# Eight buffers of parts in place of four, and the last store of a batch moved to that batch's end, in the projection of layer 4

## What was changed

The ring of buffers for parts has eight slots and eight semaphores. The store of a batch's fourth block, which stood behind the first `high` of the next batch (and for the last batch at the very end), stands at the end of its own batch, ahead of the normalisation for the batch after next. `move_parts`, shared with the projection of layer 2, now counts for any number of semaphores; for layer 2, which still has four, its waits are the same as before.

```diff
@@ move_parts
         b = g // stacks.groups_per_batch
-        for x in range(4):
-            sp.wait_ge(stored[x], 16 * (b + 1) * (per_batch // 4))
+        for n in range(min(len(stored), per_batch)):
+            x = (b * per_batch + n) % len(stored)
+            sp.wait_ge(stored[x], 16 * (1 + ((b + 1) * per_batch - 1 - x) // len(stored)))
         for to, src in stacks.moves(g):
             sp.dma_start(to, src).then_inc(stacks.filled[g], 16)
-    for x in range(4):
-        sp.wait_ge(stored[x], 16 * BATCH * (per_batch // 4))
+    for sem in stored:
+        sp.wait_ge(sem, 16 * BATCH * per_batch // len(stored))
@@ project_turned (parts[:, n % 4] becomes parts[:, n % SLOTS] throughout)
+    SLOTS = 8
-        parts, rest = s.sb("parts", [P, 4, 3, SEQ], BF16), s.sb("rest", [P, 2, SEQ])
+        parts, rest = s.sb("parts", [P, SLOTS, 3, SEQ], BF16), s.sb("rest", [P, 2, SEQ])
-        stored = [s.sem(f"stored{i}") for i in range(4)]
+        stored = [s.sem(f"stored{i}") for i in range(SLOTS)]
...
                 def high(n):
                     act.wait_ge(rot_ready, n // 2 + 1)
-                    if n >= 4:
-                        act.wait_ge(stored[n % 4], n // 4 * 16)
-                    act.activation(parts[:, n % 4, 0, :], rot[:, n % 4, :], ACT.Copy,
+                    if n >= SLOTS:
+                        act.wait_ge(stored[n % SLOTS], n // SLOTS * 16)
+                    act.activation(parts[:, n % SLOTS, 0, :], rot[:, n % 4, :], ACT.Copy,
                                    scale=SCALE[n % F]).then_inc(high_ready, 1)
...
                         if f >= 2:
                             store(n - 2)
-                        elif f == 0 and b >= 1:
-                            store(n - 1)
                         if f == 2 and b + 1 < BATCH:
                             take_raw(b + 1, 0)
                     mid(F * b + F - 1)
                     store(F * b + F - 2)
                     if b + 1 < BATCH:
                         take_raw(b + 1, 1)
+                    store(F * b + F - 1)
                     if b + 2 < BATCH:
                         normalise(b + 2)
-                store(N - 1)
```

More of the change, by code:

```diff
@@ L429, in remainder @@
                     dve.scalar_tensor_tensor(out=rest[:, n % 2, :], in0=rot[:, n % 4, :], scalar=SCALE[n % F],
-                                             in1=parts[:, n % 4, 0, :], op0=ALU.mult,
+                                             in1=parts[:, n % SLOTS, 0, :], op0=ALU.mult,
                                              op1=ALU.subtract).then_inc(rest_ready, 1)
@@ L434, in low @@
                     dve.wait_ge(mid_ready, n + 1)
-                    dve.tensor_tensor(parts[:, n % 4, 2, :], rest[:, n % 2, :], parts[:, n % 4, 1, :],
+                    dve.tensor_tensor(parts[:, n % SLOTS, 2, :], rest[:, n % 2, :], parts[:, n % SLOTS, 1, :],
                                       ALU.subtract).then_inc(low_ready, 1)
@@ L502, in mid @@
                     act.wait_ge(rest_ready, n + 1)
-                    act.activation(parts[:, n % 4, 1, :], rest[:, n % 2, :], ACT.Copy).then_inc(mid_ready, 1)
+                    act.activation(parts[:, n % SLOTS, 1, :], rest[:, n % 2, :], ACT.Copy).then_inc(mid_ready, 1)
                 def store(n):
                     act.wait_ge(low_ready, n + 1)
-                    act.dma_start(place(n), parts[:, n % 4]).then_inc(stored[n % 4], 16)
+                    act.dma_start(place(n), parts[:, n % SLOTS]).then_inc(stored[n % SLOTS], 16)
                 act.wait_ge(less_ready, 1)
```

## The computation

```python
def _L3_attn_ref(x, Wq, bq, Wk, bk, Wv, bv, Wo, bo):     # 16 heads of 16
    q = (x @ Wq.T + bq).reshape(B, T, H, D)
    k = (x @ Wk.T + bk).reshape(B, T, H, D)
    v = (x @ Wv.T + bv).reshape(B, T, H, D)
    q, k = apply_rope(q, sin, cos), apply_rope(k, sin, cos)
    scores = jnp.einsum('bqhd,bkhd->bhqk', q, k) / math.sqrt(D)
    probs = softmax(where(causal, scores, -inf))
    out = jnp.einsum('bhqk,bkhd->bqhd', probs, v).reshape(B, T, C)
    return out @ Wo.T + bo
h = h + _L3_attn_ref(_layernorm(h), ...)
```

## Baseline

| what | us |
|---|---|
| three runs | 1897.24, 1896.33, 1887.82 (median 1896.33) |
| the profiled execution | 1895.06, span 1892.6 |
| first and last store of parts issued | 1506.2 and about 1572.5 |
| first work of the attention of layer 4 | 1575.96 |
| ScalarE's waits for a free buffer of parts | 17.0, in 2 times |
| store of parts, from issue to landing | 2.5 least, 3.9 median, 16.8 longest |

### One profiled run, no edit

One profiled execution on the slowest core, in us unless ns is written; L12 is line 12 of the kernel. 1 busy time (PEld: TensorE's weight loads), 2 busy tenths in 40 slices (PEclk: granted clock), 3 DMA queues, 4 the chain that ended last, 5 costly groups with the idle time before them and its releaser, 6 DMA issues. The chain is left out here.

```text
span 1892.6 us, 24241 instructions
## 1 busy us (share of the span) xinstructions
PE 1488.6 (79%) x8568; PEld 880.3 (47%) x8568; DVE 1299.8 (69%) x2437; ACT 1025.9 (54%) x1963; POOL 214.7 (11%) x486
## 2 busy tenths in 40 slices
PE   3496558989999998597099979982999766999697
PEld 2364334435555554342074445651566443555365
DVE  5665995568988884748842356658899566774686
ACT  5374893526666665249623256541343452666796
POOL 3000000003333222000000020000000003332000
PEclk9688667979999999799598989995999786999899
DMA  4000002832322210200002000001000182620000
GB/s 104 1 7 15 1 1 93 266 99 70 96 76 70 70 35 2 96 0 1 0 0 78 0 15 1 1 8 39 1 1 1 63 182 67 96 44 2 1 18 28
DMA packets 48716, 82.66 MB, mean 44 GB/s; under 512 B 12285, under 2 KB 35581, under 8 KB 46501
## 3 DMA queue, kind: packets, MB, share of 16 engines
q1 hardware_dynamic: 27764, 58.83, 12.1%
q10 hardware_dynamic: 20064, 20.19, 3.3%
q0 software_dynamic: 768, 2.10, 0.8%
HBM read 59.56 MB, written 21.39 MB: 43 GB/s over the span
## 5 line engine op out<-in xcount | busy, mean ns | idle before, releaser
L936 ACT ACTIVATE l1a_pt<-l1a_st_ps 128x384 f32<-128x384 f32 (+1 forms) x384 | 178.8, 531 | 116.8 <-PE l1a_st_ps L841 115.0
L1010 DVE TENSOR_REDUCE l1a_top<-l1a_s_ps 128x2 f32<-128x768 f32 (+3 forms) x256 | 199.6, 819 | 38.2 <-PE l1a_s_ps L821 36.0
L785 POOL TENSOR_SCALAR_AFFINE_SELECT l1a_pt<-l1a_pt 128x256 f32<-128x256 f32 x256 | 101.4, 410 | 479.6 <-ACT l1a_pt L936 479.6
L936 ACT ACTIVATE l3a_pt<-l3a_st_ps 128x384 f32<-128x384 f32 (+1 forms) x192 | 90.2, 534 | 60.9 <-PE l3a_st_ps L841 59.5
L841 PE MATMUL l1a_st_ps<-l_qs,l_ks 98*128 98x512 bf16 (+3 forms) x512 | 113.7, 303 | 11.2 <-ACT l1a_pt L936 10.1
L815 PE MATMUL l1a_s_ps<-l_ks,l_qs 96*128 96x384 bf16 (+3 forms) x512 | 109.6, 319 | 12.2 <-PEq L207 5.0
L1010 DVE TENSOR_REDUCE l3a_top<-l3a_s_ps 128x2 f32<-128x768 f32 (+3 forms) x128 | 99.5, 820 | 25.6 <-PE l3a_s_ps L821 24.7
L856 PE MATMUL l1a_o_ps<-l1a_pt,l_v 128*32 128x512 f32 (+3 forms) x1024 | 84.5, 449 | 5.1 <-DVE l1a_o L1044 5.1
L1509 DVE CUSTOM_DVE_ANT_0 l2a_probs<-l2a_s_ps,bias_table 128x512 f32<-128x512 f32 (+3 forms) x128 | 56.1, 487 | 38.0 <-PE l2a_s_ps L1381 37.0
L815 PE MATMUL l3a_s_ps<-l_ks,l_qs 96*128 96x384 bf16 (+3 forms) x256 | 55.1, 320 | 26.2 <-PEq L393 22.4
L2492 PE MATMUL f_f_ps<-f_w_down,f_pool_a 128*128 128x256 f32 x96 | 22.8, 400 | 60.5 <-DVE f_pool_a L2309 60.5
(11 more groups left out here) (491 smaller groups left out, 3612.1 us busy)
## 6 DMA issues: line engine op xcount, KB each, us to landing
l_ks<-k SPq DMA_DIRECT2D x192, 64.0 KB, 2.3
l_qs<-q SPq DMA_DIRECT2D x192, 64.0 KB, 2.3
q<-l1p_parts ACTq DMA_DIRECT2D x16, 384.0 KB, 3.3
k<-l1p_parts ACTq DMA_DIRECT2D x16, 384.0 KB, 3.2
l_ks<-k SPq DMA_DIRECT2D x48, 128.0 KB, 5.0
l_qs<-q SPq DMA_DIRECT2D x48, 128.0 KB, 7.3
q<-l3p_parts ACTq DMA_DIRECT2D x8, 384.0 KB, 3.9
k<-l3p_parts ACTq DMA_DIRECT2D x8, 384.0 KB, 4.7
```

The lines of the kernel that those rows point to most:

```text
L785: pool.affine_select(out=tiles, in_=tiles, compare_op=ALU.is_ge, fill=0.0, base=0, pattern=[[0, 2], [1, P]], channel_multiplier=-1).then_i ...
L936: act.activation(pt[:, p % NB, i % 2, lo:hi], st_ps[:, n % 3, 0:hi - lo], ACT.Exp).then_inc(exped, 1)
L1010: ins = dve.tensor_reduce(col[:, :, qb], s_ps[:, slot:slot + 2, lo:hi], AX.X, ALU.max, negate=True)
```

## Expected

The prediction took the projection to be bound by transfers and ScalarE's waits for them: 1896.3 - 7.5 = 1888.8, less another microsecond for free share, likeliest 1888.0 us, between 1881.0 and 1895.0 in 8 cases of 10.

## Timing with the edit

Run time stayed within half a per cent, down by 0.24%.

The change takes 1891.45 us (median of 22 runs) against 1896.26 us before (22 runs): a ratio of 0.9976, 95% interval 0.9965 to 0.9986, that is 4.8 us less. The forecast was 1888.0 us, between 1881.0 and 1895.0. The runs of either kernel spread over more than 11 us, and the execution of the change that was profiled took 1897.65 us (span 1895.3), the longest of the 22. So what follows compares stretches of the traces, counted from the first high part of the projection of layer 4 to the first addition of the attention behind it, and not whole spans. That stretch was 1575.98 - 1503.44 = 72.5 us before.

What follows compares the result with a forecast made beforehand.

Steps and rivals of the forecast that it cites:

- What bounds the place: Projection of layer 4: bound by transfers and ScalarE's waits for them; not all of the 17.0 us of removed waits counts.
- The earlier start: Projection of layer 4: a batch's fourth store moves 8.4 us earlier, the ring's first loads start 7.5 us earlier.
- if the rates stay, the stage ends 7.5 us earlier: End of the layer 4 projection: at unchanged transfer rates it comes 7.5 us earlier, near 1568.5.
- The microsecond taken off for free share that could be filled: Transfer queues: part of the remaining 5 to 11% free share gets filled once no engine waits for a buffer; another microsecond.
- The other way to the end: Early loads and stores crowd each other, stage ends 3 us later, 1899 us; slower by over 0.5% had chance 0.05.
- the attention behind the stage as untouched: Attention after the projection: unchanged, so the stage's 7.5 us come straight off the kernel, 1896.3 to 1888.8.

## Looking back

### Why the prediction was right in direction and too large

The kernel took 1891.45 us, inside the stated range of 1881.0 to 1895.0, and 0.24% less than before; the forecast gave a change within 0.5% a chance of 0.57. It gained 4.8 us where the forecast of 1888.0 gave it 8.3; that the time lies inside the range owes something to the range's 14 us, as one step did not hold. The stage below is the projection of layer 4, from its first high part to the first addition of the attention.

**What bounds the place.** It was said that the projection of layer 4 is bound by transfers there, and that removing 17.0 us of ScalarE's waits for a buffer would not shorten it by 17. That held. With the earlier store of a batch's fourth block and four buffers as before, 10.2 us of such waits remain and the stage takes 67.7 us, against 68.4 and 66.0 us in two traces of the whole change and 72.5 us before. The kernel takes 0.9981 of the time before with the early store alone, 0.9978 with the eight buffers alone and 0.9976 with both, and the three intervals overlap almost entirely. As far as these intervals tell, either part alone gives as much as both and the gains do not add, which fits a limit that both run into. Which of the two gives the 4.8 us can't be told from these runs.

**The earlier start.** It was said that the fourth store of a batch moves 8.4 us and the ring's first loads start 7.5 us earlier. Counted from the first high part they start at 10.2 us in place of 19.1, 8.9 us earlier. That step was right, and a little too careful.

**The step that failed: "if the rates stay, the stage ends 7.5 us earlier".** The rates do not stay. The forecast took the share of 0.89 to 0.95 at some 200 GB/s as a number of bytes that has to get through, so that an earlier start would end as much earlier. The loads that start earlier run alone on idle queues, and there they move 136 GB/s, at a share of 101%; the stores of batch 1, issued from 9 us later, are not served until the loads are nearly through. The last of these stores lands 15.2 us after its issue, and the loads of batch 1, which wait for it, start at 39.1 us in place of 41.5: of 8.9 us, 2.4 are left (2.1 in the second trace). In the kernel before, where the loads start beside stores, later loads that ran almost alone moved 192 GB/s. The other traces divide in the same way: 131 to 136 GB/s in all four with the earlier store and neighbouring rows, 170 GB/s in the two with eight buffers and the store in its old place. Why the pace hangs on how the loads start is not shown. At the end the last four stores, issued early because of the eight buffers, again stand behind loads (1.16 MB of loads and two packets of stores in 8 us). The stage ends 4.1 us earlier in the first trace and 6.5 us in the second, where 7.5 were forecast, and the kernel gains 4.8 us, where 8.3 were forecast. The microsecond taken off for free share that could be filled was wrong as well: the share rose to 1.00 and the bytes per second fell, from 215 to 188 GB/s between 1520 and 1546 us (199 against 197 in the 28 us behind).

**The main cause.** The kernel gains 4.8 us and not 8.3 because the stage ends when the ring loads and the stores behind them have got through, and the loads of the change get through slowly: 8.9 us of head start become 2.4 by the next batch's loads. A load brings 16 rows of 8 KB into 16 neighbouring partitions, and while such loads run alone the 16 transfer engines are occupied throughout (101%) at 136 GB/s. With the 16 rows written to every sixth of 96 partitions instead, all else as in the change, the stores land 4.9 us after their issue at most (15.6 before that edit), the stage falls from 68.4 us (66.0 in a second trace) to 55.9 us, and the kernel takes 0.9929 of the time before, 1883.51 us. With the loads of batch 1 taken out of the stage instead, the last stores land within 3 us, the stage takes 58.6 us and the kernel 1885.43 us, 0.9927. So the 4.8 us are what an earlier start and an earlier issue of the last stores won behind loads that hold the engines. Both runs were made with the change in place; that the same loads set the end in the kernel before is likely (there too ScalarE's longest wait, 11.79 us, ended with the landing of a store) but was not run.

The Trainium skill, page "SBUF — State Buffer", section "Door 1: The DMA port swizzle", says that DMA bandwidth depends on how many of 16 ports the partitions reach; 16 neighbouring partitions reach 4, measured there at 104 GB/s for 1 MiB. The traces agree in kind and not in size: 136 to 192 GB/s for such loads alone (several loads are in flight at once, into different groups of 16 partitions), and at least 215 GB/s (1.29 MB in 6 us, held by their issue) for the spread rows. These reach 13 or 14 ports, an estimate by that page's formula. The ports themselves, and which engine carries which row, are not seen in a trace; the runs show the choice of partitions as the cause.

**The other way to the end.** A slower kernel, 1899 us, was forecast for the case that the early loads and the stores crowd each other. They did crowd each other, in both traces of the change, and it cost some of the gain rather than all of it. What saved the rest is not shown; it was not only that the last stores stood ready, no longer held by a buffer, as with four buffers and the earlier store the stage was as short (67.7 us).

**What stays open.** The pace of the mixed transfers differs between executions of one kernel: 68.4 and 66.0 us for the change, 65.7 and 70.8 us for the eight buffers alone. Of the kernel before there is one trace. The forecast also took the attention behind the stage as untouched, and part of what the stage wins may be given back there: in its first 25 us the granted clock was 0.72 before and 0.50 and 0.54 in the two traces of the change, so TensorE spent more of that time at 1.2 GHz (in the 28 us from 1546 it had been busy for 4.6 us in the kernel before and 5.1 in the first trace of the change), and the attention, from its first addition to ScalarE's last work on its output, took 1.4 to 2.0 us longer (171.5 us against 173.4 and 172.8). In the traces of the experiments it took 172.3 to 173.5 us as well. With one trace before, that may still be chance.

### What to carry to other kernels

A transfer share near 1 says that the engines are occupied, not that the bytes need the time: look at the GB/s beside it, by queue, and compare stretches where one queue runs alone. Before moving transfers earlier or adding buffers, ask what they will stand behind; here a store that waits holds back the next loads, and loads put in front of it cost most of what the head start brings (of 8.9 us, 2.4 are left). Where a load touches few neighbouring partitions, try the same bytes over more of them; for a contraction, the order of the rows is free as long as both operands share it.

### What the runs showed of the hardware

- The same 128 KB loads, 16 neighbouring partitions each, ran alone at 136 GB/s in the change and almost alone at 192 GB/s in the kernel before, at shares of 101% and 103%; into every sixth partition they ran at 215 GB/s, at a share of 72%. Stores from 128 partitions, with only 0.10 MB of loads beside them, moved 2.18 MB in 8 us at a share of 85.5%.
- Two queues with work did not share the engines from the start: in the trace of the change a store issued at 1525.23 moved no packet before 1534, with SyncE's 24 loads in front of it, and from 1534 to 1538 the stores got 0.11 MB against 0.52 MB of loads. In the kernel before, where the first store was issued 0.4 us after the first loads, both queues moved from the start (0.38 MB of stores and 0.34 MB of loads from 1522 to 1526). The issue of the store at 1529.63 took 1.58 us (1.55 to 1.81 us in the four traces with the earlier store and neighbouring rows), against 0.37 to 0.39 us for the stores before it. The Trainium skill, page "DMA: Bandwidth & Descriptors", section "Queues, rings and completion order", says that each engine goes round robin between the queues that have work. From 1534 to 1538 the trace fits that, with 128 packets of loads and 111 of stores; for the 9 us before, and again from 1558 to 1566 with 284 packets to 2, it does not, unless the stores' descriptors had not reached the queue, which no run here shows.
- Spread over the partitions, six loads took SyncE 3.7 us or more to issue, against 2.7 us for neighbouring rows.
